# Gated products, a layer norm and a bank wait reordered in a two-layer kernel with linear attention, a lookup FFN and a mixture of experts

**Profile.** One profiled execution on the slowest core, in us unless ns is written; L12 is line 12 of the kernel. 1 busy time (PEld: TensorE's weight loads), 2 busy tenths in 40 slices (PEclk: granted clock), 3 DMA queues, 4 the chain that ended last, 5 costly groups with the idle time before them and its releaser, 6 DMA issues.

```text
span 452.3 us, 9001 instructions
## 1 busy us (share of the span) xinstructions
PE 409.9 (91%) x2014; PEld 300.1 (66%) x2015; DVE 253.5 (56%) x675; ACT 153.3 (34%) x321; POOL 175.7 (39%) x184
## 2 busy tenths in 40 slices
PE   0999998968979897999989999999999999999684
PEld 0544443326856545448868998899889888897463
DVE  4999999999885968512122332434233313343356
ACT  1794021120234660511223343443344333443001
POOL 8980000048112067777604334253534343535100
PEclk9999999998999889899999999999999999999999
DMA  7999999963020012222246987899789957943993
GB/s 257 335 320 271 319 372 410 331 216 110 1 64 1 1 52 102 105 97 86 72 119 220 290 281 215 293 325 292 236 246 316 313 158 262 284 133 113 416 409 141
DMA packets 49662, 97.05 MB, mean 215 GB/s; under 512 B 6765, under 2 KB 24933, under 8 KB 49633
## 3 DMA queue, kind: packets, MB, share of 16 engines
q1 hardware_dynamic: 43632, 85.17, 58.7%
q0 software_dynamic: 5856, 11.54, 7.4%
q10 hardware_dynamic: 144, 0.01, 0.0%
HBM read 60.95 MB, written 39.93 MB: 223 GB/s over the span
## 4 chain that ended last, share of the span: by engine, by line
PE 54%; DVE 20%; POOL 10%; issue 7%; DMA 6%; ACT 1%; ACTq 1%; POOLq 1%; SPq 0%; DVEq 0%
PE ps L952 20%; POOL slots L554 9%; PE ps L970 8%; PE ps L971 7%; PE ps L767 5%; PE ps L812 4%; PE ps L864 4%; PE ps L779 3%; DMA ring<-late 3%; DVE ring L1076 2%; PE ps L822 2%; DVE ring L1071 2%; DVE H L1030 1%; DMA late<-H,target 1%; DVE stats L1000 1%
## 5 line engine op out<-in xcount | busy, mean ns | idle before, releaser
L569 POOL DMA_INDIRECT parts<-H,target x73 | 70.2, 962 | 117.1 <-ACT H L732 72.6
L952 PE MATMUL ps<-A,ring 128*112 128x128 f32 (+3 forms) x768 | 100.5, 287 | 1.6 <-issue 1.3
L952 PEld LDWEIGHTS ps<-A,ring 128*112 128x112 f32 (+1 forms) x768 | 95.7, 182 | 8.6 <-issue 7.5
L1345 DVE TENSOR_TENSOR H<-ps,L 64x128 f32<-64x128 f32 (+1 forms) x64 | 19.8, 309 | 113.9 <-ACT L L721 111.2
L554 POOL DMA_INDIRECT slots<-R,addr_u x48 | 48.7, 1014 | 34.2 <-issue 34.2
L732 ACT ACTIVATE H<-ps,weight 128x256 f32<-128x256 f32 (+1 forms) x79 | 35.6, 470 | 55.1 <-PE ps L971 53.5
L970 PE MATMUL ps<-ring,L 112*128 112x256 f32 (+1 forms) x158 | 48.5, 388 | 0.6 <-DVE L L1348 0.4
L971 PE MATMUL ps<-ring,H 128*128 128x256 f32 (+1 forms) x158 | 47.1, 379 | 0.0
L791 PE MATMUL ps<-xT,W 128*128 128x512 f32 (+1 forms) x88 | 39.2, 598 | 4.8 <-DVE H L1030 3.6
L721 ACT ACTIVATE L<-ps 112x256 f32<-112x256 f32 (+1 forms) x64 | 26.0, 408 | 50.0 <-PE ps L952 48.8
L791 PEld LDWEIGHTS ps<-xT,W 128*128 128x128 f32 (+1 forms) x88 | 15.9, 187 | 27.7 <-issue 26.1
(11 more groups left out here) (168 smaller groups left out, 583.7 us busy)
## 6 DMA issues: line engine op xcount, KB each, us to landing
ring<-in_wgu SPq DMA_DIRECT2D x32, 704.0 KB, 4.6
slots<-zeros SPq DMA_DIRECT2D x1, 12384.0 KB, 52.4
A<-slots SPq DMA_DIRECT2D x64, 129.0 KB, 3.3
ring<-in_wda SPq DMA_DIRECT2D x32, 224.0 KB, 4.9
parts<-zeros SPq DMA_DIRECT2D x1, 6144.0 KB, 66.2
R<-parts SPq DMA_DIRECT2D x8, 768.0 KB, 11.9
late<-zeros SPq DMA_DIRECT2D x1, 4096.0 KB, 38.3
ring<-in_wdc SPq DMA_DIRECT2D x32, 128.0 KB, 5.4
```

The lines of the kernel that those rows point to most:

```text
L569: pool.indirect_dma_start(out=out, in_=ye[0:m, u, e, j], out_offset=bass.IndirectOffsetOnAxis(ap=target[0:m, u, e, j:j + 1], axis=0), in_o ...
L952: mm = pe.matmul(out, rgu[u][:, e, c, lo:lo + m], xeT[:, b, e, c, 0:n], start=c == 0, stop=c == DC - 1)
```

**Starting point.**

| what | value |
|---|---|
| median of 3 runs | 455.77 us (454.79 to 457.74) |
| the profiled execution | 453.99 us, span 452.3 us |
| TensorE matmuls busy | 409.9 us (91%) |
| VectorE busy | 253.5 us (56%) |
| GpSimd busy | 175.7 us (39%) |
| ScalarE busy | 153.3 us (34%) |
| chain that ended last | PE 54%, DVE 20%, POOL 10%, issue 7%, DMA 6% |

**Computes.**

```python
xn = _layernorm(x)
s = _L0_attn_ref(xn, W_qkv, W_out)      # phi(q)*cumsum(phi(k)*v) / (phi(q)*cumsum(phi(k)) + EPS) @ W_out.T
g = _silu(_L0_ffn_ref(xn, lut, gate_idx, up_idx, down_idx))   # SwiGLU, weights = lut[idx], 688 wide
x = x + s * g
xn = _layernorm(x)
s = _L1_attn_ref(xn, Wq, Wk, Wv, Wo)    # softmax attention over channels
g = _silu(_L1_ffn_ref(xn, ...))         # top 6 of 64 experts, 176 wide, plus a shared SwiGLU, 352 wide
x = x + s * g
```

**Patch.** Four reorderings. (1) Products 1 to 5 stand at other decode steps, product 5 among them instead of after; of the products among the scans, 8 follows the first scan, 9 the second, 10 the first chunk's q features, 11 the third scan. (2) The moments and norm of the first four token tiles stand ahead of the last quotient `quotient(1, 1)`; the router's first logits stand ahead of `outs(1)`; ScalarE copies both chunks of the transposed first half, where VectorE had one. (3) `gated(2)` and `gated(3)` follow the first half's top-6 choice, and `locate(0)` goes ahead of the second half's moments. (4) The wait for the bank of the value mix's first job stands behind the shared expert's gate/up, which precedes that job's matmuls.

```diff
             def take_xT1(hf):
                 act.copy(xT[:, 1, half[hf]], ps[:, 2 * hf + 1]).then_inc(s_xTb, 1)
-                if hf == 1:
-                    act.copy(xT[:, 0, half[hf]], ps[:, 2 * hf]).then_inc(s_xTa, 1)
+                act.copy(xT[:, 0, half[hf]], ps[:, 2 * hf]).then_inc(s_xTa, 1)
...
                 transposes(lambda t: rows[:, t, 0], s_xn1, range(TH))
+                logits(0)
             outs(1)
...
-            logits(0)
...
-                bank_free(pe, j)
+                if (kind, n) != ("vmix", 0):
+                    bank_free(pe, j)
...
                             mm3.then_inc(s_gu1, 1)
+                        bank_free(pe, j)
                     pe.wait_ge(s_at, n + 1)
...
-            look_up(*cut(2), inner_at((9, 0), (15, 1)))
+            look_up(*cut(2), inner_at((9, 0), (14, 1), (18, 2)))
             dve.wait_ge(s_drest, 32)
-            look_up(didx[:, WD_F:], wd0[:, WD_F:], inner_at((2, 2), (9, 3), (16, 4)))
+            look_up(didx[:, WD_F:], wd0[:, WD_F:], inner_at((5, 3), (11, 4), (18, 5)))
...
-            inner(5)
             link(phi(k_sb, kv_sb, 0))
...
                 dve.tensor_tensor_scan(k_sb[:, c], keep, k_sb[:, c], 0.0, ALU.mult, ALU.add)
+                inner((8, 11)[c])
                 dve.tensor_tensor_scan(kv_sb[:, c], keep, kv_sb[:, c], 0.0, ALU.mult, ALU.add)
-                inner(8 + 2 * c)
+                if c == 0:
+                    inner(9)
                 phi(q_sb, qe_sb, c).then_inc(s_scan, 1)
-                inner(9 + 2 * c)
+                if c == 0:
+                    inner(10)
...
-            quotient(1, 1)
             if not stage:
+                quotient(1, 1)
...
             moments(x1_ready, tiles_of[0])
             normalise(2, tiles_of[0], row_of, s_xn1)
-            take_xT(1, 0)
+            quotient(1, 1)
...
+            subtract_peak(0)
+            choose(0)
             gated(2)
             gated(3)
-            subtract_peak(0)
-            choose(0)
+            locate(0)
             moments(x1_ready, tiles_of[1])
-            locate(0)
             fill_rows(0)
```

**Forecast.** It took the addresses and GpSimd's scatters to bound the expert loop's start: 455.8 less about 2.6, with about 1 us given back and a quicker second projection's over 1 us roughly cancelling, gave 453.3 us, range 450.2 to 456.2.

**After the run.** New time over old: 0.9959, so close to no change.

The changed kernel takes 452.78 us (median of 12 runs; the kernel before, beside it, 455.17). The ratio is 0.9959, with a 95% interval of 0.9942 to 0.9976: faster by 0.4%, within the forecast range, by a little less than forecast (the medians alone give 0.9947; eight of the changed kernel's runs took 451.73 to 452.97 us and four 454.44 to 455.72, for which the runs show no cause). The profiled execution has a span of 450.8 us, against 452.3.

What follows compares the result with a forecast made beforehand.

Steps and rivals of the forecast that it cites:

- The binding path: At the expert loop's start, GpSimd's scatters and TensorE's jobs nearly level, 0.96 us apart; afterwards the scatters alone bind.
- The VectorE step: Upstream on VectorE, product 10 about 6 us sooner, quotients only about 0.6 us, first output projection about 4 us sooner.
- slow matmuls behind the new gaps: Slower-side case: they hold back logits and loop start while the last quotient delays the second half, giving 457.5 us.
- The address term: Attention jobs and addresses 2.6 us sooner: second output projection starts 1.2 us earlier, logits of 1.9 us leave the path.
- a quicker second projection: Second output projection, 5.31 us before after idle time, may run faster and add over 1 us of gain.
- the give-back: Ahead of the expert loop, a longer TensorE idle may slow the matmuls after it and give about 1 us back.
- The shared gate/up: On TensorE, its 3.92 us wait goes, its third group waits for VectorE's product; jobs finish 4 to 5 us sooner, mostly idle.

**Why the prediction was right in total and wrong in its terms.**

**Main cause.** The kernel is 0.4% faster because the first half's expert addresses are ready 5.01 us sooner (152.84 instead of 157.85), so that the row of 48 scatters starts sooner and the scattered rows are back 4.73 us sooner (224.85 instead of 229.58). It is no more than 0.4% because 2.79 us of that are lost at once: TensorE, whose jobs now end at 220.5, idles 4.33 us until the rows come, and its granted clock then stands at 0.50 and averages 0.59 over the next 7 us, so that the loop's first 24 gate/up matmuls take 6.31 us instead of 3.52. With four useless matmuls put into that stretch the clock stayed at 1.00, the group took 3.52 us again, and the kernel 449.0 us, ratio 0.9886 (0.9842 to 0.9931) against 0.9959 (0.9942 to 0.9976).

**The binding path: right.** The prediction said that GpSimd's scatters, started by the addresses, and TensorE's jobs were nearly level at the loop's start, and that the scatters alone would bind after the change. In the trace after, the loop's first transposes wait for the rows (4.33 us, ended by the transfer from the slots).

**The VectorE step: right.** It said that product 10, which releases the down projections, comes about 6 us sooner and that the quotients move only about 0.6 us. The product moved from 103.04 to 97.24, and the second quotient's end from 117.30 to 116.73. TensorE therefore finished the down projections early and waited 2.90 us for that quotient. The first output projection started 4.12 us sooner (about 4 forecast), but took 5.37 us instead of 3.61, at a clock of 0.68; the prediction had feared slow matmuls behind the new gaps. Here they cost the path little, as VectorE waited only 0.36 us for that projection; at the loop's start they cost 2.79.

**The address term: the mechanism was right, the size was off.** The forecast was 2.6 us, the trace has 5.01. The forecast's two terms, a second output projection that starts 1.2 us sooner and 1.9 us of logits taken out of the path behind it, add to 3.1; where the other 0.5 went is not said. The step that failed is the duration of the second output projection, which the 2.6 us leave at the 5.31 us of the trace before. Its start moved 1.63 us, it took 3.72 us, which is 1.59 less, and the logits, as foreseen, left the path behind it, worth 1.73: together 4.95 us, by which the attention jobs moved, and the addresses with them. The prediction did name a quicker second projection, at over 1 us, but set it off against the give-back.

Before, that projection came after 2.95 us without a matmul and a burst of 1.41 us, and the clock in it was 0.68; after, it ran at 1.00. Why is open. With the gated products alone put back, the work ahead of it and the idle time just before it (0.69 us against 0.83) were nearly the same as in the changed kernel, and it still took 5.30 us at a clock of 0.69.

**The give-back: the mechanism was right, the size was off.** It was put at about 1 us and measured 2.79. The two misses, some 2.4 us and 1.8 us with opposite signs, are why the total came out near the forecast: in part that is luck. A further 0.44 us was lost between the loop's first groups and the end of the span (1.94 ahead, then 1.5); the runs do not settle where.

**The shared gate/up: a cost that the prediction did not see.** The prediction said that TensorE's jobs would finish 4 to 5 us sooner and that most of this would be idle time. They finished 8.1 us sooner (220.53 instead of 228.62), as the attention jobs began 4.95 us sooner, a wait of 2.37 us took the place of the one of 3.92, and the second half's logits with the attention jobs behind them took 10.78 us instead of 12.41. Of this 3.4 us became idle time (4.33 us instead of 0.96), and idle time is not free here. With the bank wait moved alone the kernel took 456.46 us, slower than before (ratio 1.0032, 1.0015 to 1.0048): 4.07 us idle, then 5.90 us for the first group. With everything but that move it took 450.81 us, ratio 0.990 (0.9875 to 0.9925), better than the whole change. The prediction charged about 1 us to the idle time as a whole, and did not say that one of the four parts works against the others.

**Which part carries the gain.** With the products moved alone the addresses came at 155.47 and the ratio was 0.996 (0.9945 to 0.9975). With all but the products moved they came at 157.63 and the ratio was 1.0012 (0.9996 to 1.0028). So the moved products are needed. The norm, the logits and the top-6 choice moved as well bring the addresses from 155.47 to 152.84; which of these does it was not tested. That this is worth time shows where the bank wait stays in its old place: 0.990 with the products and these moved, 0.996 with the products alone.

The Trainium skill, "TensorE: Matmul & The Clock Gate", section "Why this matters for your kernels", advises against idle gaps between bursts of matmuls, since the engine goes back to its lower clock. The traces agree: first groups of 5.90 and 6.31 us after the gaps of 4.07 and 4.33 us, and 3.52 us where the gap was filled.

**What to carry to other kernels.**

Where two engines arrive at a meeting point, speeding up the one that is not last can slow the kernel: here TensorE waited longer and restarted at a lower clock (ratio 1.0032 with the bank wait alone moved). Before a duration is carried over from the old trace, look at the granted clock of its stretch and at what ran before it, since both can change with a reordering. Ahead of a long dense loop, useless matmuls in the gap paid here (449.0 us against 452.78); work that could be put off might serve there too, which no run tried.

**What the runs showed of the hardware.**

The loop's first 24 gate/up matmuls, the same work in every kernel, took 3.52 us after 0.96 us of idle TensorE (the kernel before), 4.96 us after 2.60, 5.25 us after 3.13, 5.90 us after 4.07, 6.48 us after 4.10 (the changed kernel with the products put back) and 6.31 us after 4.33; with the useless matmuls in the gap, which left 0.59 us idle, they took 3.52 us. That a stretch of 2.60 us already cost 1.44 us, and that the loss in the changed kernel reached 2.79 us, was not expected. One execution of each kernel is behind these figures.

GpSimd's product of two tiles of 128x512 fp32, which ran beside VectorE's scans and the features of q, took 6.70 us in the trace after, while its later ones took 1.26 to 1.71 us; VectorE's own two operations right behind the second scan went from 0.98 and 1.23 us to 1.70 and 2.17 us. VectorE began the first scan 0.41 us ahead of the kernel before (89.71 instead of 90.12), and its first quotient 0.25 us behind it (106.67 instead of 106.42). In the changed trace (GpSimd, then VectorE):

```profile
97.30 6.70 POOL L538 TENSOR_TENSOR A<-A 128x512 f32<-128x512 f32 x1 [64.78 <-DVE A L1121]
103.96 1.71 POOL L539 TENSOR_TENSOR A<-A 128x512 f32<-128x512 f32 x1
```
```profile
102.84 1.70 DVE L1120 TENSOR_SCALAR A<-A 128x1024 f32<-128x1024 f32 x1
104.57 2.17 DVE L1121 SCALAR_TENSOR_TENSOR A<-A 128x1024 f32<-128x1024 f32 x1
```

The Trainium skill, "SBUF — State Buffer", section "SBUF: two separate sides", has VectorE and GpSimd share one pair of ports under an exclusive lock, held for a whole instruction. These rows agree with such a wait, but no run isolated it.
